# Weights of the feed-forward stage rounded in pieces during the gated MLP stage

## The edit

A `Shared` set of tiles now lives through both stages. Its `region` first holds the MLP's fp32 weights; once those are split, its first three parts take the rounded bf16 weights of the feed-forward stage, and its tail two staging buffers of 128 x 2048 elements. In groups 1 to 7 of the MLP, at the steps f other than 0, 2, 5 and 10, VectorE does one slot of work after the gated product: the absolute sum of a piece of 2048 columns, the scale, two clip passes, or the last pass that writes bf16. Each weight has four pieces, each loaded twice (once to be summed, once to be rounded), by DMAs that ScalarE issues. TensorE adds up the sums over partitions and pieces. The Hadamard matrices are loaded at the end of the MLP. The feed-forward stage's own loads, sums and passes are gone. The groups are written out in the program, without a loop. Cut to its core:

```diff
+FW = 4 * D
+PIECE = 2048
+NPC = DC * FW // PIECE
+HALF = DC * FW // 2
+class Shared:
+    def __init__(self, nc, stack, n):
+        st = Store(nc, stack, "s_")
+        self.region = st.sb("region", [P, n])
+        self.wscale = st.sb("wscale", [P, 3])
+        self.ident = st.sb("ident", [P, P])
+        self.rounded = [self.region[:, i * HALF:(i + 1) * HALF].bitcast(BF16) for i in range(3)]
+        tail = 3 * HALF
+        self.stage = [self.region[:, tail + i * PIECE:tail + (i + 1) * PIECE] for i in range(2)]
...
 def mlp_phase
...
-        w_g, w_u = sb("wg", [P, DC, FC * P]), sb("wu", [P, DC, FC * P])
-        w_d = sb("wd", [P, FC, D])
+        w_g, w_u = (shared.region[:, i * size:(i + 1) * size].rearrange("p (c n) -> p c n", c=DC) for i in range(2))
+        w_d = shared.region[:, 2 * size:3 * size].rearrange("p (f n) -> p f n", n=D)
...
+        slots = iter([(g, f) for g in range(1, NG) for f in range(FC) if f not in (0, 2, HOIST, FC - 1)])
+        ROUND, TOTAL, FETCH = {}, {}, {(0, FC - 1): [0, 1]}
+        def consumed(at, n):
+            g, f = at
+            if n + 2 < 6 * NPC:
+                FETCH.setdefault((g, f + 1), []).append(n + 2)
+        for i in range(3):
+            for j in range(NPC):
+                at = next(slots)
+                ROUND[at] = ("sum", i, j)
+                consumed(at, 2 * NPC * i + j)
+            TOTAL[at[0], at[1] + 1] = i
+            next(slots)
+            ROUND[next(slots)] = ("scale", i, 0)
+            for j in range(NPC):
+                ROUND[next(slots)] = ("clip", i, j)
+                at = next(slots)
+                ROUND[at] = ("whole", i, j)
+                consumed(at, 2 * NPC * i + NPC + j)
...
         @block.sync
...
-            groups(sp, NG, body)
+            for g in range(NG):
+                body(g, g == NG - 1)
+            sp.wait_ge(f_done, 6 * NPC)
+            for dst, src in ((shared.had, consts["had"]), (shared.had1, consts["had1"])):
+                sp.dma_start(dst, src).then_inc(h_ready, 16)
             keep(NG - 1)
...
         @block.tensor
...
                     if f:
                         down(f - 1)
+                    if (g, f) in TOTAL:
+                        total(TOTAL[g, f])
...
+            def total(i):
+                pe.wait_ge(f_done, 2 * NPC * i + NPC)
+                for j in range(NPC):
+                    mm = pe.matmul(wtotal[:, i:i + 1], ones[:], wsum[:, i, j:j + 1],
+                                   start=(j == 0), stop=(j == NPC - 1))
+                mm.then_inc(f_total, 1)
...
         @block.scalar
...
+                    for n in FETCH.get((g, f), ()):
+                        fetch(n)
...
+            def fetch(n):
+                i, j = n // (2 * NPC), n % NPC
+                if n < 2:
+                    act.wait_ge(w_ready, 3 * PIECES)
+                else:
+                    act.wait_ge(f_done, n - 1)
+                src = weights[i].rearrange("p k n -> p (k n)")[:, j * PIECE:(j + 1) * PIECE]
+                act.dma_start(shared.stage[n % 2], src).then_inc(f_ready[n % 2], 16)
...
         @block.vector
...
                     dve.wait_ge(a_ready, g * FC + f + 1)
...
+                    if (g, f) in ROUND:
+                        rounding(*ROUND[g, f])
...
+            def rounding(step, i, j):
+                if step == "scale":
+                    dve.wait_ge(f_total, i + 1)
+                    V.tensor_scalar(shared.wscale[:, i:i + 1], wtotal[:, i:i + 1], 1.0 / (FW * D), QEPS,
+                                    ALU.mult, ALU.max).then_inc(f_scale, 1)
+                    dve.wait_ge(f_scale, i + 1)
+                    V.reciprocal(winv[:, i:i + 1], shared.wscale[:, i:i + 1]).then_inc(f_inv, 1)
+                    return
+                n = 2 * NPC * i + (j if step == "sum" else NPC + j)
+                w = shared.stage[n % 2]
+                if step == "sum":
+                    dve.wait_ge(f_ready[n % 2], 16 * (n // 2 + 1))
+                    V.tensor_reduce(wsum[:, i, j:j + 1], w, AXX, ALU.add, apply_absolute_value=True)\
+                        .then_inc(f_done, 1)
+                elif step == "clip":
+                    dve.wait_ge(f_ready[n % 2], 16 * (n // 2 + 1))
+                    dve.wait_ge(f_inv, i + 1)
+                    V.tensor_scalar(w, w, winv[:, i:i + 1], 1.0, ALU.mult, ALU.min).then_inc(f_step, 1)
+                    dve.wait_ge(f_step, 2 * (NPC * i + j) + 1)
+                    V.tensor_scalar(w, w, -1.0, MAGIC, ALU.max, ALU.add).then_inc(f_step, 1)
+                else:
+                    dve.wait_ge(f_step, 2 * (NPC * i + j) + 2)
+                    V.tensor_scalar(shared.rounded[i][:, j * PIECE:(j + 1) * PIECE], w, MAGIC, None, ALU.subtract)\
+                        .then_inc(f_done, 1)
...
 def ffn_phase
...
-            for i in range(2):
-                sp.dma_start(wf[i][:], weights[i].rearrange("p k n -> p (k n)")).then_inc(w_ready[i], 16)
-            for dst, src in ((ident, consts["ident"]), (had, consts["had"]), (had1, consts["had1"])):
-                sp.dma_start(dst[:], src).then_inc(c_loaded, 16)
             sp.dma_start(xn_t[:], xn[0:P, :]).then_inc(xn_ready, 16)
-            sp.wait_ge(wq_ready, 1)
-            sp.dma_start(wf[0][:], weights[2].rearrange("p k n -> p (k n)")).then_inc(w_ready[2], 16)
...
-            pe.wait_ge(c_loaded, 16 * 3)
-            for i in range(3):
-                pe.wait_ge(wsum_ready, i + 1)
-                pe.matmul(RQ.banks[1][:, i:i + 1], ones[:], wsum[:, i:i + 1], start=True, stop=True).then_inc(wtot, 1)
-            pe.wait_ge(wsc, 3)
...
-            for i in range(3):
-                w = wf[i % 2]
-                dve.wait_ge(w_ready[i], 16)
-                V.tensor_reduce(wsum[:, i:i + 1], w[:], AXX, ALU.add, apply_absolute_value=True)\
-                    .then_inc(wsum_ready, 1)
...
-                V.tensor_scalar(w[:], w[:], winv[:, i:i + 1], 1.0, ALU.mult, ALU.min).then_inc(wq_step, 1)
-                dve.wait_ge(wq_step, 2 * i + 1)
-                V.tensor_scalar(w[:], w[:], -1.0, MAGIC, ALU.max, ALU.add).then_inc(wq_step, 1)
-                dve.wait_ge(wq_step, 2 * i + 2)
-                V.tensor_scalar(wb[i][:], w[:], MAGIC, None, ALU.subtract).then_inc(wq_ready, 1)
...
 def build
...
+    with ExitStack() as stack:
+        shared = Shared(nc, stack, 3 * DC * a["mwg"].shape[-1])
+        mlp_phase(nc, x1, xm, a["mwg"], a["mwu"], a["mwd"], a["mvec"], a, x2, xn, spent, shared, weights)
+        ffn_phase(nc, x2, xn, shared, outs)
```

More of the change, by code:

```diff
@@ L50, in sems @@
         return [self.sem(f"{name}{i}") for i in range(n)]
[L53 to L60, removed]
 class Ring:
@@ L1260, in delta_phase, with mlp_phase @@
     return st.taken
-def mlp_phase(nc, x1, xm, wgate, wup, wdown, vecs, consts, x2, xn, spent):
+MAGIC = 1.5 * 2.0 ** 23
+QMAX, QMIN, QEPS = 127.0, -128.0, 1e-5
+FW = 4 * D
[11 more added lines that the diff above has]
+        self.stage = [self.region[:, tail + i * PIECE:tail + (i + 1) * PIECE] for i in range(2)]
+        self.had = self.region[:, tail:tail + DC * D // 2].bitcast(F16).rearrange("p (c n) -> p c n", c=DC)
+        self.had1 = self.region[:, tail + PIECE:tail + PIECE + P]
+        assert tail + 2 * PIECE <= n
+def mlp_phase(nc, x1, xm, wgate, wup, wdown, vecs, consts, x2, xn, spent, shared, weights):
     NG = x1.shape[0] // GT
@@ L1278, in mlp_phase @@
         sb, sem, sems = st.sb, st.sem, st.sems
-        w_g, w_u = sb("wg", [P, DC, FC * P]), sb("wu", [P, DC, FC * P])
-        w_d = sb("wd", [P, FC, D])
+        size = DC * FC * P
+        w_g, w_u = (shared.region[:, i * size:(i + 1) * size].rearrange("p (c n) -> p c n", c=DC) for i in range(2))
+        w_d = shared.region[:, 2 * size:3 * size].rearrange("p (f n) -> p f n", n=D)
         g_pair, u_pair = (sb(n, [P, 2, DC, FC * P], F16) for n in ("g_pair", "u_pair"))
@@ L1283, in mlp_phase @@
         vec = sb("vec", [P, DC])
-        ident = sb("ident", [P, P])
+        ident = shared.ident
+        ones = sb("ones", [P, P])
+        wsum, winv = sb("wsum", [P, 3, NPC]), sb("winv", [P, 3])
+        wtotal = st.bank("wtotal")
         eps = sb("eps", [P, 2])
@@ L1310, in mlp_phase @@
         half, y_ready, stored = sem("half"), sem("y_ready"), sem("stored")
+        f_ready, f_done, f_total, f_scale, f_inv, f_step, h_ready = (
+            sems("f_ready", 2), sem("f_done"), sem("f_total"), sem("f_scale"), sem("f_inv"), sem("f_step"),
+            sem("h_ready"))
         st_ready, mv_ready, std_ready, rstd_ready, yn_ready, kept = (
@@ L1348, in body @@
                     sp.dma_start(x2[bass.ds(g * GT + t * P, P), :], y[:, t, :]).then_inc(stored, 16)
-                if not (isinstance(g, int) and g == 0):
+                if g:
                     keep(g - 1)
@@ L1355, in keep @@
                     sp.dma_start(xn[bass.ds(g * GT + t * P, P), :], yn[:, t, :]).then_inc(kept, 16)
-            groups(sp, NG, body)
+            for g in range(NG):
```

(68 more changed lines are left out.)

## The program it belongs to

```python
# gated MLP, weights in fp32
h2 = _rms(x, mlp_norm_w)
x = x + silu(h2 @ Wgate.T) * (h2 @ Wup.T) @ Wdown.T

# feed-forward stage on the layer-normed x
def weight_quant(w):                       # ternary, absmean
    scale = clip(mean(abs(w)), 1e-5)
    return clip(round(w / scale), -1, 1) * scale
def h_bitlinear(x, w):
    return act_quant(fwht(x)) @ weight_quant(w).T
gate, up = h_bitlinear(x, w_gate), h_bitlinear(x, w_up)
out = h_bitlinear(silu(gate) * up, w_down)
```

## Where the time went without the edit

| what | value |
|---|---|
| time, median of 3 runs (lowest, highest) | 3486.78 us (3486.4, 3488.26) |
| time of the profiled execution | 3488.72 us |
| span of the profiled execution | 3486.9 us |
| TensorE busy | 2896.4 us, 83% of the span |
| VectorE busy | 2105.3 us, 60% |
| ScalarE busy | 1244.3 us, 36% |
| GpSimd busy | 483.6 us, 14% |
| HBM read, written | 249.22 MB, 41.94 MB |

### One profiled run, no edit

The page is one execution under the profiler, slowest core; times in us unless marked ns, Lnnn a source line. Parts: engine busy times, 40 slices in busy tenths (PEclk is TensorE's granted clock), DMA queues, the critical chain, the costliest instruction groups (busy, mean ns, idle before and its releaser), DMA issues. The chain is left out here.

```text
span 3486.9 us, 66859 instructions
## 1 busy us (share of the span) xinstructions
PE 2896.4 (83%) x26534; PEld 1603.1 (46%) x26534; DVE 2105.3 (60%) x3180; ACT 1244.3 (36%) x1890; POOL 483.6 (14%) x214
## 2 busy tenths in 40 slices
PE   7999995876787778778754899999998089999998
PEld 3444442434444454444443444444443056666665
DVE  3334332599988989898982433233233756666666
ACT  2222211443534434353421422122221055666655
POOL 0000001000000000000000000000000057777676
PEclk9999997887898978889865899999999599999999
DMA  7989985000010010101002311111110301111111
GB/s 255 335 306 332 329 293 210 1 19 1 2 37 24 16 39 2 38 2 37 14 14 73 120 49 60 60 60 60 60 48 37 158 25 36 39 36 42 36 36 34
DMA packets 115455, 294.09 MB, mean 84 GB/s; under 512 B 13920, under 2 KB 18912, under 8 KB 113856
## 3 DMA queue, kind: packets, MB, share of 16 engines
q1 hardware_dynamic: 115264, 291.21, 23.6%
HBM read 249.22 MB, written 41.94 MB: 84 GB/s over the span
## 5 line engine op out<-in xcount | busy, mean ns | idle before, releaser
L1817 POOL TENSOR_TENSOR d_zb<-d_za 128x1024 f32<-128x1024 f32 x32 | 75.4, 2355 | 2399.1 <-DVE d_za L1890 2399.1
L791 PE MATMUL b_e<-b_hT,b_wqkv 128*128 128x512 f32 x768 | 331.7, 593 | 0.0
L1502 DVE SCALAR_TENSOR_TENSOR c_av<-c_r,c_sg 128x512 f32<-128x512 f32 x88 | 60.8, 691 | 417.4 <-PE c_r L1374 409.9
L1174 DVE TENSOR_TENSOR b_tmp<-b_L,b_U 128x1984 f32<-128x1984 f32 (+30 forms) x248 | 301.5, 1216 | 15.3 <-ACT b_L L952 11.1
L1176 DVE TENSOR_TENSOR b_U<-b_U,b_tmp 128x1984 f32<-128x1984 f32 (+30 forms) x248 | 303.8, 1225 | 8.5
L1374 PE MATMUL c_r<-c_hT,c_g_pair 128*128 128x512 f16 x1056 | 262.6, 402 | 12.7 <-DVE c_hT L1493 12.7
L1374 PE MATMUL c_r<-c_hT,c_u_pair 128*128 128x512 f16 x1056 | 243.8, 381 | 0.0
L1374 PE MATMUL c_d<-c_d_pair,c_aT 128*128 128x512 f16 x1056 | 241.0, 379 | 0.0
L1682 PE MATMUL d_m<-d_wb,d_xiT 128*128 128x512 bf16 x1024 | 229.2, 382 | 3.7 <-ACT d_xiT L1796 2.4
L791 PEld LDWEIGHTS b_e<-b_hT,b_wqkv 128*128 128x128 f32 x768 | 145.3, 190 | 186.5 <-issue 186.5
L1121 DVE SCALAR_TENSOR_TENSOR b_raw<-b_e,b_cw,b_raw 128x496 f32<-128x496 f32 (+2 forms) x288 | 201.3, 715 | 39.6 <-ACT b_raw L966 30.3
(11 more groups left out here) (227 smaller groups left out, 5073.4 us busy)
## 6 DMA issues: line engine op xcount, KB each, us to landing
a_cT<-in_ctxT SPq DMA_DIRECT2D x128, 512.0 KB, 9.8
a_cn<-in_ctx SPq DMA_DIRECT2D x128, 512.0 KB, 9.1
a_x_ln<-in_x SPq DMA_DIRECT2D x8, 1024.0 KB, 16.2
a_cw<-in_ctx SPq DMA_DIRECT2D x128, 64.0 KB, 9.6
a_x_res<-in_x SPq DMA_DIRECT2D x32, 256.0 KB, 11.7
x<-a_x_out SPq DMA_DIRECT2D x32, 256.0 KB, 11.3
b_xg<-x SPq DMA_DIRECT2D x8, 1024.0 KB, 5.7
b_xr<-x SPq DMA_DIRECT2D x32, 256.0 KB, 2.7
```

Source lines behind the costliest of these rows:

```text
L791: mm = pe.matmul(p[:], w_qkv[:, i, k, c * P:(c + 1) * P], hT[:, k, :], start=(k == 0), stop=(k == DC - 1))
L1174: V.tensor_tensor(tmp[:, :, s + 1:S, :], lo, us, ALU.mult).then_inc(prod, 1)
L1502: V.scalar_tensor_tensor(av[:], p[:], AS / (WS * HS), sg[:, f % 2, :], ALU.mult, ALU.mult)\
L1817: nc.gpsimd.tensor_tensor(o[:, :, 0, :], a[:, :, 0, :], a[:, :, 1, :], ALU.add).then_inc(bf, 1)
```

## Measured

The edit saved 2.2% of the run time.

The changed kernel takes 3409.97 us (median of 4 runs, 3405.92 to 3410.54) against 3486.65 us before (4 runs, 3486.4 to 3488.26): a ratio of 0.9776, 95% interval 0.9763 to 0.9788, 76.7 us less. The profiled execution took 3405.92 us and spans 3404.0 us.

A forecast was written before the change was run, and what follows sets the result against it. The prediction took TensorE to bound the MLP stage, and a weight load and VectorE's rounding to hold up the feed-forward stage's entry. It summed 3486.8 - 80 + 3 = 3410 us, range 3402 to 3424.

The forecast's parts named there:

- The hole: Entry of the feed-forward stage: the wait from first load to first rotation goes almost whole, 80 us less.
- What remains of it: Entry of the feed-forward stage: one 256 KB load, four transposes and the split stay, 5 us in all.
- The price on VectorE: MLP stage: rounding in quarter pieces adds 66 us of VectorE work in 36 steps, at most 2.2 us per step.
- the second half of the step: MLP stage: the added VectorE work is hidden, as a step lasts about 7.8 us and VectorE idles three quarters of it.
- The price on TensorE: MLP stage: twelve one-column fp32 products, 0.6 us each after a pause and less in a running stream; 3 us allowed.
- The slow start: Start of the feed-forward stage: the first rotation's 3.57 us on TensorE stays as it was.
- The way to a slower kernel: MLP stage: all rounding slots exposed (66 us) plus stalled instruction supply, about 3508 us; chance of slower 0.02.
- The 4 us per written-out group: MLP stage: written-out loop bodies stall instruction supply, about 4 us in each of eight groups, in the slower case.
- The sum: Whole kernel: 3486.8 us before, less 80 us, plus 3 us on TensorE, gives 3410 us.

## Looking back

### Why the prediction held, and where its terms were off

**The hole.** The prediction put the gain where the feed-forward stage opens: between its first load and its first rotation (the product with the Hadamard matrix) lay a weight load and three rounds of a sum and three passes on VectorE, behind which the split of the activations queued, while TensorE had next to no work. It expected 80 us less. This is the main cause of the outcome, and it is shown: the stretch fell from 85.3 us to 5.9 us in one profile and 5.8 us in another, 79.4 us, and the time fell by 76.7 us. With the loops of the MLP written out alone, and the rounding left between the stages, the stretch stayed at 85.6 us and the kernel took 3490.2 us beside 3487.26 us before; with the rounding left out altogether it was 5.7 us and the kernel took 3408.84 us.

One wait in the hole was not in the prediction's chain. In the kernel before, the first sum ends at 2723.2 us, but its total on TensorE waits for the Hadamard matrix, which was loaded behind two weights (timeline of the kernel before):

```profile
2714.53 8.69 DVE L1833 TENSOR_REDUCE d_wsum<-d_wf 128x1 f32<-128x8192 f32 x1 [11.85 <-DMA d_wf<-in_fwg]
...
2726.02 0.59 PE L1650 MATMUL d_q<-d_wsum,d_ones 128*128 128x1 f32 x2 [37.32 <-DMA d_had<-in_had]
```

So of the 85.3 us, 12.2 us pass before the first sum starts and 2.8 us are this wait; the sums and passes on VectorE take some 66 us. The change removes all three, as it also loads the weights and the Hadamard matrices during the MLP; what each is worth alone was not tested.

**What remains of it.** An allowance of 5 us was made for load, transposes and split; the trace has 5.9 us: 2.8 us to the transposes, 1.1 us for them, and 2.0 us to the rotation. The start of the rotation was forecast at 2707.4 us; it came at 2702.9 us in the first profile, whose earlier stages had ended sooner, and at 2707.8 us in the second.

**The price on VectorE.** The rounding of a quarter weight was sized at a quarter of the wide operations, 66 us in all and at most 2.2 us per slot (the share of it that is done in one step). That was the term that was off in size: it is 72.2 us, 2.29 us for a sum and 2.5 us for a clip slot, because each instruction carries a fixed part that the quarter doesn't shrink (below). It didn't matter, as the second half of the step held: the work is hidden. A step (one inner chunk of a group) lasts 7.8 us on TensorE; a slot begins when the gated product is handed over, and 3.3 us remain after a sum before VectorE has its next input (timeline of VectorE in the changed kernel):

```profile
2035.68 0.69 DVE L1579 TENSOR_TENSOR c_aT<-c_av,c_aT 128x512 f16<-128x512 f32 x1 [0.68 <-ACT c_aT L1507]
...
2036.41 2.29 DVE L1632 TENSOR_REDUCE c_wsum<-s_region 128x1 f32<-128x2048 f32 x1
...
2042.03 0.69 DVE L1574 SCALAR_TENSOR_TENSOR c_av<-c_r,c_sg 128x512 f32<-128x512 f32 x1 [3.33 <-PE c_r L1423]
```

With every slot doubled, 69 us more on VectorE, the kernel took 3410.23 us, and without any slot 3408.84 us, against 3409.97 and 3412.48 us in the two comparisons of the changed kernel. So the price of all the rounding, with its 25 MB of loads, lies within the few us by which executions differ.

**The price on TensorE.** The prediction allowed 3 us for the twelve one-column products. Each set of four takes 0.95 us on TensorE, in between two chunks that otherwise start 2.59 us apart (timeline of TensorE in the changed kernel):

```profile
2080.62 2.75 PE L1423 MATMUL c_d<-c_d_pair,c_aT 128*128 128x512 f16 x12
2083.21 0.95 PE L1465 MATMUL c_wtotal<-c_wsum,c_ones 128*128 128x1 f32 x8
2084.02 2.75 PE L1423 MATMUL c_r<-c_hT,c_g_pair 128*128 128x512 f16 x12
```

The next chunk starts 0.81 us later than it would, and three sets make 2.4 us. The MLP stage as a whole became 1.0 and 1.3 us longer in the two profiles. From the start of its second group to that of its eighth, the changed kernel takes 574.0 and 574.4 us, the one without rounding 572.6 us: 1.4 and 1.8 us. The groups that hold no total are about 0.2 us shorter than they are without rounding (95.2 against 95.4 us); why was not tested.

**The slow start.** It was expected to stay, and it stayed: for the 20 us from the first rotation on TensorE has a granted clock of 0.60 on average, most of it at 1.2 GHz, whether it came out of a hole of 85 us with a few small products in it or of a pause of 17 us. Windows of the changed kernel, within the MLP and after the entry:

```profile
2600.00:2670.00 70.00, 70.00 (x327) 31.72 (x325) 17.40 (x32) 14.39 (x22) 0.00 (x0) 1.00 0.03 12
2702.80:2723.00 20.20, 15.08 (x48) 6.42 (x49) 4.68 (x11) 6.04 (x8) 0.00 (x0) 0.60 0.06 19
2723.00:2744.00 21.00, 20.17 (x136) 14.33 (x135) 10.73 (x24) 10.34 (x19) 11.07 (x5) 1.00 0.11 26
```

In the kernel before, the 20.4 us from the first rotation on had the same 0.60 and the 21 us behind them 1.00. The first eight products of the rotation take 3.57 us in both kernels, and later ones 1.73 us. The page "TensorE: Matmul & The Clock Gate" of the Trainium skill (The HAM clock gate) says that the throttled state is the array's default and that activity releases it; the traces agree, with a granted clock of 0.50 in the 5.8 us ahead of the first rotation, behind the pause, and 1.00 in the 21 us from 2723 us on. So nothing of the gain comes from the clock at this entry.

**The way to a slower kernel.** It was: every slot exposed, and stalled instruction supply in the written-out bodies. Neither half came. The slots cost nothing that can be told from the scatter, whether left out or doubled. The 4 us per written-out group stood on no row of the trace, and none of it showed: six written-out groups took 572.8 us where the loop took 573.1 us.

**The sum.** 3486.8 - 80 + 3 = 3410 us met 3409.97 us to within 0.1 us, and that closeness is luck: its terms were off by more and made up for each other. By the second profile of the changed kernel the terms are -79.4 us for the gap, +1.3 us in the MLP, +1.9 us in the feed-forward stage, which the prediction had left out, and -1.7 us ahead of the MLP, which is scatter. In the first profile the last term was -6.4 us.

### What to carry to other kernels

Preparation of a later stage's constants that stands between two stages can cost nearly its whole length there, here 79 of 85 us, whatever its engine's average load is; look for the stretch where the bottleneck engine has next to no work, and for an earlier stage in which the preparing engine waits for another one. Cut the work into pieces that fit the wait of one step, here 2.5 us into 5.7 us, start each right after the hand-over that the bottleneck engine needs next, and check that memory for it becomes free in time. When two profiles are compared, cut them at marks of the stages: here one execution differed by 6 us in stages that the change didn't touch.

### What the runs showed of the hardware

The VectorE instructions that ran at two sizes have a fixed part. The one-source pass in fp32 took 4.43 us over 8192 columns and 1.227 us over 2048: 0.52 ns per column, and about 0.16 us that stays. The sum took 8.68 us and 2.286 us: 1.04 ns per column, and again about 0.16 us. Four pieces in place of one whole cost 0.48 us more per pass. The page "VectorE: DVE Perf Modes" of the Trainium skill (The TRN2 errata) says that a large tile pays such a cost once and many small ones pay it each, and puts the measured term at about 150 cycles, by estimate 0.156 us at the 0.96 GHz that it gives; the traces agree, with 0.16 us.

The last TensorE product of the kernel, 16 instructions, took 3.64 us in the trace before at a granted clock of 1.00 and 4.61 us in the changed kernel at 0.78 (the chains of waits of the kernel before and of the changed one: start, us, what):

```profile
3479.99 3.64 PE d_q L1716 x16
```

```profile
3396.08 4.61 PE d_q L1787 x16
```

With the loops written out alone it took 4.53 us, so the moved rounding is not what slowed it. From the start of the transposes just ahead of it to its own start there were 2.85 us before and 3.84 us in the changed kernel; the two together are the 1.9 us by which the feed-forward stage grew. TensorE had idled for 2.45 us ahead of these transposes in the trace before and for 5.39 us in the changed kernel. There is one profile of the kernel before, so whether the faster end belongs to that kernel or to that execution is open, and so is what decides the clock there.
